# The last attention of a four-layer kernel put into one block, with the latent keys stationary in its product with probabilities

## The edit

Norm, selection of own rows, latents, folding of weights and the loop become one block, in which each engine has one stream of instructions. The arrival of the weights is awaited inside it. Value folding goes to pairs of heads in one bank region, with half of each doubled `wv` set to zero by GpSimd. The probabilities are divided by their sums on VectorE before they are transposed, one unit at a time; the product with them has the latents stationary (kvz: 64 latents beside 64 zeros, on one side for even and on the other for odd heads), makes a pair of heads' output in feature-major form directly, and is run once a head. The transposes of o and the tile `kvb` are gone; `pr` is held for three units, PT for two heads.

```diff
-            layer_norm(nc, g)
-            own_tiles(nc, g)
-            arrive(nc, {"first": first, **g["ln_sig"], **g["own_sig"]}, first, pairs)
...
+        norm = norm_scratch(nc, ctx, g)
+        pb = lambda n, s: ctx.enter_context(nc.sbuf_tensor("mp_" + n, s, F32))
+        t1, sq, sqk, rn, rnk = pb("t1", [P, S]), pb("sq", [QM, 2, SQ]), pb("sqk", [KL, S]), pb("rn", [P, SQ]), pb("rnk", [P, S])
         HB = 8
+        FOLD_Q, LAT_Q, LAT_K, ROT, SS_Q, SS_K, FOLD_V, KVT = ((ps[2], ps[3]), (ps[4], ps[5])), ps[1], ps[6], ps[7], ps[2], ps[3], (ps[4], ps[5]), ps[7]
+        kvz = sb("kvz", [P, 2, CH, 2 * KL])
+        q, t2 = sb("q", [P, 3, SQ]), sb("t2", [P, SQ])
+        pr, PT = sb("pr", [P, 3, S]), sb("PT", [P, 2, CH, SQ])
+        oT = sb("oT", [P, NH // 2, SQ])
+        NU, NP = NH * CHQ, NH // 2
+        nm, rs = sb("nm", [P, NU]), sb("rs", [P, NU])
+        turn_bank = lambda u: ps[(1, 5)[u % 2]]
+        y_bank = [ps[0], ps[2]]
+        LAG = 4
...
+                def fold_q(c, i):
+                    for h in range(HB):
+                        last = pe.matmul(FOLD_Q[c][i][0:QM, h * KL:(h + 1) * KL], wqn[:, c * HB + h, i * QM:(i + 1) * QM],
+                                         wk[:, c * HB + h, :], start=True, stop=True)
+                    last.then_inc(sig["wab_ps"], 1)
+                def fold_v(n):
+                    pe.wait_ge(sig["wab"], 2 + n + 1 if n < 2 else 4)
+                    if n >= 2:
+                        pe.wait_ge(sig["wvo"], n - 1)
+                    for h in range(4 * n, 4 * n + 4):
+                        r = h // 2 % 2
+                        last = pe.matmul(FOLD_V[n % 2][:, r * D:(r + 1) * D], wv[:, h, :], wo[:, h, :], start=(h % 2 == 0), stop=(h % 2 == 1))
+                    last.then_inc(sig["wvo_ps"], 1)
+                def latents(bank, rows, c0, src):
+                    for k in range(K2):
+                        last = pe.matmul(bank, wa[:, k, c0:c0 + rows], src[:, k, :], start=(k == 0), stop=(k == K2 - 1))
+                    last.then_inc(pre["lat_ps"], 1)
...
                 def turn(u):
-                    v = turn_of_unit(u)
-                    pe.wait_ge(sig["e"], u + 1)
-                    if v >= 2:
-                        pe.wait_ge(sig["pt"], v - 1)
+                    pe.wait_ge(sig["pn"], u + 1)
+                    if u >= 2:
+                        pe.wait_ge(sig["pt"], u - 1)
                     for j in range(KEYS[u % CHQ]):
-                        last = pe.transpose(turn_bank(v)[:, j * P:(j + 1) * P], pr[:, u % 3, j * P:(j + 1) * P], ident[:])
+                        last = pe.transpose(turn_bank(u)[:, j * P:(j + 1) * P], pr[:, u % 3, j * P:(j + 1) * P], ident[:])
                     last.then_inc(sig["pt_ps"], 1)
-                def turn_pair(p):
...
-                def attend(u):
...
+                def attend(h):
+                    p, side = h // 2, h % 2
+                    pe.wait_ge(sig["pt"], CHQ * (h + 1))
+                    if h == 0:
+                        pe.wait_ge(sig["kvt"], 2)
+                    if side == 0 and p >= 2:
+                        pe.wait_ge(sig["ot"], p - 1)
+                    for j in range(CH):
+                        first = min(t for t in range(CHQ) if KEYS[t] > j)
+                        last = pe.matmul(ps[6 + p % 2][:, first * P:SQ], kvz[:, side, j, :], PT[:, h % 2, j, first * P:SQ],
+                                         start=(side == 0 and j == 0), stop=(side == 1 and j == CH - 1), skip_group_check=True)
                     last.then_inc(sig["pv"], 1)
...
+                pe.wait_ge(second, 16 * len(pairs2))
+                fold_q(0, 0)
+                fold_q(0, 1)
+                turn_rows(pe, g)
+                fold_q(1, 0)
+                pe.wait_ge(first, 16 * len(pairs))
+                pe.wait_ge(g["ln_sig"]["fm"], K2)
+                latents(LAT_K[:], P, QL, xn_fm)
+                latents(ROT[:], 2 * DR, QL + KL + 2 * DR, xn_fm)
+                pe.wait_ge(pre["own"], CHQ * SHARERS)
+                latents(LAT_Q[0:QM, 0:SQ], QM, 0, own_fm)
+                latents(LAT_Q[0:QM, SQ:2 * SQ], QM, QM, own_fm)
+                fold_q(1, 1)
+                pe.wait_ge(sig["wab"], 2)
+                pe.wait_ge(pre["sq"], 1)
+                pe.matmul(SS_K[:], ones[0:KL, :], sqk[:], start=True, stop=True).then_inc(pre["ss"], 1)
+                pe.wait_ge(pre["sq"], 2)
+                pe.matmul(SS_Q[:, 0:SQ], ones[0:QM, :], sq[:, 0, :], start=True, stop=False)
+                pe.matmul(SS_Q[:, 0:SQ], ones[0:QM, :], sq[:, 1, :], start=False, stop=True).then_inc(pre["ss"], 1)
+                pe.wait_ge(pre["clear"], 2)
+                fold_v(0)
+                fold_v(1)
+                pe.wait_ge(pre["out"], 1 + 2)
                 project(0, 0)
                 project(0, 1)
-                pe.wait_ge(sig["kvb"], 1)
+                pe.wait_ge(pre["kr"], 1)
                 for t in range(CH):
-                    last = pe.transpose(ps[2][:, t * KL:(t + 1) * KL], kvb[:, t * P:(t + 1) * P], ident[0:KL, 0:KL])
+                    last = pe.transpose(KVT[:, t * KL:(t + 1) * KL], kf[0:KL, t * P:(t + 1) * P], ident[0:KL, 0:KL])
                 last.then_inc(sig["kvt_ps"], 1)
+                fold_v(2)
                 project(1, 0)
                 project(1, 1)
+                fold_v(3)
                 for u in range(NU):
                     h, t = u // CHQ, u % CHQ
                     scores(u)
...
                     if t == CHQ - 1 and h + 2 < NH:
                         project(h + 2, 0)
                         project(h + 2, 1)
-                    for p in range(NH // 2 - 1):
-                        if u == PAIR(p):
-                            turn_pair(p)
-                    if u >= 3:
-                        attend(u - 3)
+                    if u >= LAG and u % CHQ == LAG % CHQ:
+                        attend((u - LAG) // CHQ)
                 turn(NU - 2)
-                attend(NU - 3)
                 turn(NU - 1)
-                pe.wait_ge(sig["e"], NU)
-                most = range(NH // 2 - 1)
+                attend(NH - 2)
+                most = range(NP - 1)
+                pe.wait_ge(sig["ot"], NP - 1)
                 out(0, most)
-                attend(NU - 2)
-                attend(NU - 1)
+                attend(NH - 1)
                 out(1, most)
-                turn_pair(NH // 2 - 1)
-                pe.wait_ge(sig["pt"], NU + NH // 2)
+                pe.wait_ge(sig["ot"], NP)
                 for t in range(CHQ):
-                    out(t, [NH // 2 - 1])
+                    out(t, [NP - 1])
+            @block.gpsimd
+            def _(pool):
+                pool.wait_ge(second, 16 * len(pairs2))
+                pool.memset(wv[:, 0::2, KL:], 0.0).then_inc(pre["clear"], 1)
+                pool.memset(wv[:, 1::2, 0:KL], 0.0).then_inc(pre["clear"], 1)
...
                 def turned(u):
-                    n, v = KEYS[u % CHQ], turn_of_unit(u)
-                    act.wait_ge(sig["pt_ps"], v + 1)
-                    if u >= 3:
-                        act.wait_ge(sig["pv"], u - 2)
-                    act.activation(PT[:, u % 3, 0:n, :], turn_bank(v)[:, 0:n * P].rearrange("p (j n) -> p j n", n=P),
+                    h, t, n = u // CHQ, u % CHQ, KEYS[u % CHQ]
+                    act.wait_ge(sig["pt_ps"], u + 1)
+                    if t == 0 and h >= 2:
+                        act.wait_ge(sig["pv"], h - 1)
+                    act.activation(PT[:, h % 2, 0:n, t * P:(t + 1) * P], turn_bank(u)[:, 0:n * P].rearrange("p (j n) -> p j n", n=P),
                                    ACT.Copy).then_inc(sig["pt"], 1)
+                def attended(p):
+                    act.wait_ge(sig["pv"], 2 * (p + 1))
+                    act.activation(oT[:, p, :], ps[6 + p % 2][:, 0:SQ], ACT.Copy).then_inc(sig["ot"], 1)
+                def folded_q(c, i):
+                    act.wait_ge(sig["wab_ps"], 2 * c + i + 1)
+                    act.activation(wq[:, i, c * HB:(c + 1) * HB, 0:KL], FOLD_Q[c][i][0:QM, :].rearrange("p (h c) -> p h c", c=KL),
+                                   ACT.Copy).then_inc(sig["wab"], 1)
+                def folded_v(n):
+                    act.wait_ge(sig["wvo_ps"], n + 1)
+                    act.activation(wvo[:, 2 * n:2 * n + 2, :], FOLD_V[n % 2][:].rearrange("p (r n) -> p r n", n=D), ACT.Copy
+                                   ).then_inc(sig["wvo"], 1)
+                def reciprocal_norm(ready, to, bank, n):
+                    act.wait_ge(pre["ss"], ready)
+                    st.link(act.activation(to, bank, ACT.Ln, scale=1.0 / n, bias=eps[:, 0:1]))
+                    act.activation(to, to, ACT.Exp, scale=-0.5).then_inc(pre["rn"], 1)
+                st = Steps(act, pre["order"])
+                norm_deviation(act, g, norm)
+                act.preload_act_table_set("natural_log_exp_and_others")
+                folded_q(0, 0)
+                folded_q(0, 1)
```

(159 more changed lines are left out.)

13 lines of the change are left out of this document (3 added, 10 removed).

## The computation

```python
def _L3_attn_ref(hidden, w_kv_a, q_a_gamma, w_qb, kv_a_gamma, w_kvb, w_o):
    NH, DN, DR, DV, QL, KL = 16, 128, 64, 128, 192, 64
    fused = hidden @ w_kv_a
    q_c, kv_c, k_pe = fused[..., :QL], fused[..., QL:QL + KL], fused[..., QL + KL:]
    q = (_rmsnorm(q_c, q_a_gamma) @ w_qb).reshape(b, s, NH, DN + DR)
    q_nope, q_pe = q[..., :DN], q[..., DN:]
    kv = (_rmsnorm(kv_c, kv_a_gamma) @ w_kvb).reshape(b, s, NH, DN + DV)
    k_nope, v = kv[..., :DN], kv[..., DN:]
    q_pe = q_pe * cos + _rotate_half(q_pe) * sin
    k_pe = k_pe[:, :, None, :] * cos + _rotate_half(k_pe[:, :, None, :]) * sin
    q_full = concatenate([q_nope, q_pe])
    k_full = concatenate([k_nope, broadcast(k_pe, NH)])
    scores = einsum('bqhd,bkhd->bhqk', q_full, k_full) / sqrt(DN + DR)
    probs = softmax(where(causal, scores, -1e30), axis=-1)
    attn = einsum('bhqk,bkhd->bqhd', probs, v)
    return attn.reshape(b, s, NH * DV) @ w_o
```

## Where the time went without the edit

| | us |
|---|---|
| median of 3 runs (lowest, highest) | 1015.44 (1013.32, 1057.64) |
| the profiled execution's own time | 1011.7 |
| its span, slowest core (all cores) | 1010.0 (996.0 to 1010.0) |
| PE busy in the span | 819.4 (81%) |
| DVE busy in the span | 642.0 (64%) |
| ACT busy in the span | 487.9 (48%) |

### Its profile

How to read it: one execution, slowest core, us unless ns; L and a number is a source line. 1 busy time by engine, 2 the same in 40 slices (tenths; PEclk the granted TensorE clock), 3 DMA queues, 4 the chain that set the end, 5 groups by cost and what they waited for, 6 DMA issues and landing times. The chain is left out here.

```text
span 1010.0 us, 12899 instructions; the slowest of 8 cores (996.0 to 1010.0 us)
## 1 busy us (share of the span) xinstructions
PE 819.4 (81%) x4167; PEld 611.0 (60%) x4167; DVE 642.0 (64%) x1404; ACT 487.9 (48%) x974; POOL 297.7 (29%) x362
## 2 busy tenths in 40 slices
PE   3559956688889798897998888998568994889987
PEld 2124423457875577766687666896346883667776
DVE  3989987588645877557776568653336665157631
ACT  4466623665556555556556365543213333225532
POOL 3684510168740457603558017000200000000000
PEclk9779997699999999999999989999788997789998
DMA  6000003003000030000020030000578000200000
GB/s 198 1 0 1 1 1 109 1 1 105 22 1 21 1 105 23 1 21 1 22 85 22 2 91 1 1 1 1 147 286 281 1 1 2 92 1 1 1 2 11
DMA packets 17298, 42.02 MB, mean 42 GB/s; under 512 B 7376, under 2 KB 8688, under 8 KB 15184
## 3 DMA queue, kind: packets, MB, share of 16 engines
q1 hardware_dynamic: 15568, 30.86, 9.6%
q0 software_dynamic: 1664, 10.34, 3.0%
HBM read 36.67 MB, written 0.26 MB: 37 GB/s over the span
## 5 line engine op out<-in xcount | busy, mean ns | idle before, releaser
L1772 DVE SCALAR_TENSOR_TENSOR dr_qkv<-bank,dr_cw,dr_qkv 128x511 f32<-128x511 f32 (+2 forms) x96 | 71.2, 746 | 9.2 <-ACT dr_qkv L1464 6.9
L1653 POOL TENSOR_SCALAR_AFFINE_SELECT dr_L<-dr_L 128x512 f32<-128x512 f32 x16 | 10.1, 634 | 222.6 <-DVE dr_L L1790 222.6
L1194 PE MATMUL bank<-dr_W,dr_X 128*128 128x128 f32 x384 | 53.5, 283 | 23.8 <-DVE dr_W L1820 23.7
L1194 PEld LDWEIGHTS bank<-dr_W,dr_X 128*128 128x128 f32 x384 | 48.1, 192 | 37.7 <-DVE dr_W L1820 34.3
L1526 ACT ACTIVATE dr_X<-bank 128x256 f32<-128x256 f32 x96 | 35.5, 382 | 70.6 <-PE bank L1180 70.6
L1130 PE MATMUL bank<-xn_fm,dr_wq 128*128 128x512 f32 x128 | 63.0, 620 | 2.4 <-DVE dr_A L1803 2.4
L1680 POOL COPY dr_Lc<-dr_L 128x256 f32<-128x256 f32 x96 | 52.9, 597 | 8.7 <-PE bank L1184 8.7
L765 PE MATMUL bank<-e_part,e_w 128*128 128x512 f32 (+1 forms) x200 | 53.6, 414 | 0.8 <-DVE shared L931 0.8
L530 POOL TENSOR_TENSOR ma_dbx<-ma_u,ma_b_row 128x512 f32<-128x512 f32 x32 | 43.6, 1370 | 34.7 <-DVE ma_h L632 34.7
L1332 PE MATMUL bank<-dr_wo,dr_o 128*128 128x256 f32 x128 | 34.7, 418 | 16.5 <-DVE dr_o L1915 16.5
L632 DVE TENSOR_TENSOR_SCAN ma_h<-ma_da,ma_dbx 128x512 f32<-128x512 f32 x32 | 45.8, 1430 | 2.3 <-POOL ma_dbx L530 1.3
(11 more groups left out here) (384 smaller groups left out, 2297.1 us busy)
## 6 DMA issues: line engine op xcount, KB each, us to landing
e_w<-in_e_w POOLq DMA_DIRECT2D x4, 1328.0 KB, 14.7
dr_wq<-in_dr_wq SPq DMA_DIRECT2D x4, 1024.0 KB, 6.8
e_w<-in_e_w POOLq DMA_DIRECT2D x1, 2560.0 KB, 24.0
e_w<-in_e_w SPq DMA_DIRECT2D x1, 2048.0 KB, 11.4
dr_wg<-in_dr_wg SPq DMA_DIRECT2D x4, 512.0 KB, 7.9
dr_wo<-in_dr_wo SPq DMA_DIRECT2D x4, 512.0 KB, 4.2
mla_wo<-in_mla_wo SPq DMA_DIRECT2D x1, 2048.0 KB, 10.5
mla_wqn<-in_mla_wqn SPq DMA_DIRECT2D x1, 1536.0 KB, 9.1
```

The costliest lines, as they stand in the source:

```text
L1194: last = pe.matmul(ps[WB[j]][:, HW + q * P:HW + (q + 1) * P], X[:, j, q, :], W[:, j, of_pair(q)], start=True, stop=True)
L1772: ins = dve.scalar_tensor_tensor(out=qkv[:, i, n:], in0=ps[TILE[i]][:, 0:S - n], scalar=cw[:, i, 3 - n:4 - n], in1=qkv[:, i, n:], op0=ALU. ...
```

## Expected

The prediction took waits between engines and at block ends to bound the front, and TensorE the loop. Savings of 22 + 1.5 + 3 - 1 = 25.5 us gave 990 us, 8 times in 10 between 983 and 1001.

## Measured

Change in run time: -2.6%.

The changed kernel takes 986.42 us (median of 4 runs, 985.2 to 987.72) against 1014.38 us; the ratio is 0.9738, 95% interval 0.9719 to 0.9757. It is 2.6% faster. Medians here are over all executions; ratios and averages leave out those in which the granted clock of one half of the chip's cores had dropped and the time was some per cent longer.

What follows compares the result with a forecast made beforehand.

Steps and rivals of the forecast that it cites:

- The front: From the norm to the first scores: query folding fills the norm, the rest follows with little waiting; saves about 22 us.
- 7 us until the rows are turned: Start of the front: about 7 us pass until the rows are turned, while half the query folding fills the norm.
- the second half of the query folding 5: In the front, after the rows are turned: TensorE still has the other half of that folding, 5 us.
- the latents 9: In the front, after the rows are turned: TensorE's latents take 11.56 us, nearer 9 at a full clock.
- the value folding 7: In the front, before the first scores: TensorE's value folding takes 8.7 us, nearer 7.
- projections and transposes 2 to 3: In the front, before the first scores: TensorE also has 2 to 3 us of projections and transposes.
- The first heads at full clock: Start of the loop: the first head ran at half clock; TensorE kept busy gives back 1 to 2 us.
- The loop: Loop over heads, bound by TensorE: could save 4 to 5 us, taken as 3, with 1 us lost at its end.
- the new product's price: In the loop: 8 longer matmuls cost about the same as 12 short ones, 1.45 us a head.
- VectorE's work: In the loop: added scalings and a reciprocal, about 0.9 us, bring VectorE to roughly 4.2 us of a 4.5 us head.
- The rival: VectorE bounds the loop at 5.3 us a head, front recovers only 10 us: 1016 us; within 2% had chance 0.18.
- The sum: Whole kernel: 22 + 1.5 + 3 - 1 = 25.5 us saved, or 2.5%.

## Review

### Why the prediction was right, and where one of its steps was wrong

The main cause of the 2.6% is the stretch from the norm to the first scores, which fell from 51.85 to 26.54 us. With that front alone, and the loop as it was, the kernel took 984.88 us, as little as the whole change (986.42 us); with the loop alone, 1016.11 us.

*The front, forecast 22 us, measured 25.3.* The mechanism was the one named: TensorE's work in the shadow of the norm, and the work behind it with little waiting. It was undersized by 3 us. The forecast's terms, each with what the timeline has: 7 us until the rows are turned, 6.4; the second half of the query folding 5, measured 3.2; the latents 9, measured 7.2 with their sums of squares; the value folding 7, measured 7.4; projections and transposes 2 to 3, measured 2.3. So the misses are the folding, which runs at full clock, and the latents. In these I had overlooked that the key latents and their unrotated columns now share one product, so that the row's latents take 8 matmuls (3.65 us) where they took 12 (6.01 us, some at the lower clock; 5.56 at the upper).

Of the gain, 4.7 us are the query folding in the norm's shadow and the clock that it brings, shown by moving it behind the latents. What the clock alone gives was measured with products that fill idle time in the old kernel and that nobody reads: about 8.9 us of the front on five of the eight cores, 8 on two, and 4.6 on the slowest, where the clock fell once more. That is over a third of the 24.3 us that the front gained on most cores. The rest is overlap: selection of rows, norms of the latents, rotation and weight folding run beside each other and no block end stands between them; how much belongs to the block ends themselves was not separated. The Trainium skill, page Perfetto Trace Analysis, section Optimization Strategy, says that regimes with different most-contended engines may gain from being interleaved; this case agrees, with TensorE at 1.98 of 11.8 us in the norm before and 11.39 of 11.4 after.

*The first heads at full clock, forecast 1.5 us, measured 2.4*: behind the new front the old loop took 82.53 us instead of 84.88. Of this, 1.3 us are the clock, as forecast: with the idle products in the old kernel, whose first scores ran at full clock too, the loop took 83.58. The other 1.05 us the forecast did not have: the second head's query is projected and rotated while TensorE still folds values.

*The loop, forecast 3 us of gain less 1 at its end, measured 2.8 us of loss.* This step failed. At full clock the old loop took 82.53 us and the new one 85.30; 2.2 us of the loss lie between the third and the last projection and 0.6 behind it, where 1 was forecast. TensorE's work did fall, as the forecast said: with the scaling left out, the period was 4.34 us a head, TensorE busy 30.00 of 30 us, against 4.75 before (a pair of heads in 9.51 us). And the new product's price was as forecast, 1.47 us for 8 matmuls against 1.45 for 12. VectorE's work was near the forecast too: 24.95 of 30 us, or 4.0 a head where 4.2 was forecast. What failed is the step that took the loop as bound by TensorE still, because VectorE's work is shorter than a head. The extra reciprocal and scaling, with which VectorE now divides each unit's probabilities by their sums ahead of the transposes, do not only fill its idle time; they lie in a cycle that runs through both engines: projection, scores, maxima, scaling, rotation, next projection. It takes 4.82 us although neither engine is full (28.70 and 24.95 of 30 us). With the scaling left out the loop fell from 85.30 to 76.98 us. With the rotation of the next head's queries ahead of it, the same work in another order, it rose to 89.15, since the scaled unit's transposes stand ahead of the projection in TensorE's order.

*The rival*, VectorE as the bound at 5.3 us a head with a front that recovers only 10 us, looked at the right engine in the loop but at its total work, which does not bind (24.95 of 30 us), and was wrong on the front.

*The sum* held by luck in part, because the errors cancel: against the forecast the front gave 3.3 us more and the first heads 0.9, the loop 4.8 less. The slowest cores' spans differ by 26.5 us where 25.5 was forecast, with 1.25 us in the two-expert stage behind the attention and 0.36 from an earlier start of the norm. These two are not shown to be the change's. The two experts took 27.30 us on the slowest core before, but 24.1 to 24.2 on the other seven, and between 24.4 and 26.1 after; on the slowest core before, their first four matmuls took 2.05 us, on another core in the same execution 1.10, so what differs is the clock there. The median time fell by 28.0 us, the cores' average span by 25; the difference lies in which core is the slowest, and no run explains it further.

### What to carry to other kernels

Where small serial stages follow each other, put the work that depends on none of them (here the folding of weights) into one stream with them; the gain is overlap, fewer waits, and a TensorE clock that is up, which alone was 8.9 of 24.3 us here. Cut all cores' timelines and not only the slowest one's, which may owe its place to a stretch at the lower clock: here 4.6 us on the slowest core stood for 8.9 on five others. Judge work that is added to an engine with idle time by the cycle it enters and not by that idle time: walk from one projection to the next and add what must happen in between, through every in-order queue. If a change has two parts, time them apart: here the second part cost 2.8 us that the first one hid.

### What the runs showed of the hardware

- The clock fell to its lower level over short gaps. In the kernel before, TensorE ended the folding with its granted clock back at the upper level, idled 1.51 us at a block end, ran four matmuls in 1.10 us and four small transposes in 0.46, idled 1.92 us, and took 2.07 us for the next four matmuls of the same shape.
- The same gap does not always do it. In the kernel before with idle products added, each core idled 1.5 to 1.6 us at the block end ahead of the query folding, behind the same matmuls; on core 3 the folding then took 8.62 us, on the other seven 5.62.
- VectorE's scaling of 512 columns took 0.49 us where 256 took 0.35, a maximum over a bank 0.69 where 256 took 0.42: per column the scaling costs half. The Trainium skill, page VectorE: DVE Perf Modes, section The perf-mode tier table, puts a float32 `tensor_scalar` in SBUF at twice the rate and `tensor_reduce` at the single one; the trace agrees with 0.14 against 0.27 us for 256 more columns.
